# Row maxima of an attention kernel: from TensorE transposes to 32x32 transposes on VectorE

**Trace summary.** One profiled execution on the slowest core, in us unless ns is written; L12 is line 12 of the kernel. 1 busy time (PEld: TensorE's weight loads), 2 busy tenths in 40 slices (PEclk: granted clock), 3 DMA queues, 4 the chain that ended last, 5 costly groups with the idle time before them and its releaser, 6 DMA issues.

```text
span 202.2 us, 6308 instructions
## 1 busy us (share of the span) xinstructions
PE 190.5 (94%) x2503; PEld 160.7 (79%) x2503; DVE 143.7 (71%) x302; ACT 117.8 (58%) x274; POOL 81.6 (40%) x158
## 2 busy tenths in 40 slices
PE   6998999989999999999999999999999999999990
PEld 6997788877777788877788887878887988888880
DVE  2797989898899896779695778887356114740784
ACT  6655466756987887786584168867558414113300
POOL 8598698923471127021240501223613105520332
PEclk9999999999999999999999999999999999999998
DMA  6637334264414523004231000000000000000014
GB/s 165 243 83 202 94 93 122 55 163 114 155 31 109 155 86 84 3 8 137 76 95 52 20 5 6 5 2 6 0 5 5 3 3 0 0 0 0 5 59 148
DMA packets 14254, 13.13 MB, mean 65 GB/s; under 512 B 2352, under 2 KB 13456, under 8 KB 14224
## 3 DMA queue, kind: packets, MB, share of 16 engines
q1 hardware_dynamic: 9712, 9.17, 15.9%
q10 hardware_dynamic: 4512, 3.55, 6.5%
HBM read 5.13 MB, written 1.05 MB: 31 GB/s over the span
## 4 chain that ended last, share of the span: by engine, by line
PE 82%; DVE 10%; issue 2%; DMA 2%; ACTq 1%; POOL 1%; ACT 1%; POOLq 0%
PE ps L860 27%; PE ps L1030 14%; PE ps L980 12%; PE ps L894 9%; PE ps L854 8%; PE ps L885 6%; DVE mneg L771 6%; PE ps L923 6%; DMA qstack<-rotated_q 2%; DVE x2n L413 1%; ACTq L450 1%; DVE stats L689 1%; ACT probs L640 1%; DVE trig L395 0%; ACT oT L566 0%
## 5 line engine op out<-in xcount | busy, mean ns | idle before, releaser
L771 DVE TENSOR_REDUCE mneg<-ps 128x2 f32<-128x512 f32 x128 | 81.5, 683 | 17.3 <-PE ps L885 16.9
L640 ACT ACTIVATE probs<-ps 128x512 f32<-128x512 f32 x128 | 69.1, 596 | 16.5 <-PE ps L894 15.9
L894 PEld LDWEIGHTS ps<-qstack,kstack 32*128 32x128 f32 x576 | 33.6, 185 | 10.0 <-issue 9.3
L894 PE MATMUL ps<-qstack,kstack 32*128 32x128 f32 x576 | 40.7, 282 | 0.4 <-DMA qstack<-mT 0.4
L885 PE MATMUL ps<-kstack,qstack 32*128 32x256 f32 x288 | 36.6, 345 | 1.1 <-DMA qstack<-rotated_q 0.7
L980 PE MATMUL ps<-probs,vaug 128*32 128x128 f32 x1024 | 33.1, 275 | 0.2 <-DVE mneg L771 0.2
L1030 PE MATMUL ps<-down,trig 128*128 128x256 f32 x128 | 29.8, 381 | 0.4 <-DVE mneg L771 0.4
L860 PE MATMUL ps<-x2nT,up 128*128 128x256 f32 x128 | 30.2, 384 | 0.0
L980 PEld LDWEIGHTS ps<-probs,vaug 128*32 128x32 f32 x1024 | 26.4, 110 | 3.4 <-issue 1.5
L550 POOL TENSOR_SCALAR mnat<-mneg 128x8 fp32r<-128x8 f32 x28 | 6.1, 217 | 54.8 <-DVE mneg L771 54.5
L1030 PEld LDWEIGHTS ps<-down,trig 128*128 128x128 f32 x128 | 23.7, 190 | 3.5 <-issue 0.5
(11 more groups left out here) (97 smaller groups left out, 249.9 us busy)
## 6 DMA issues: line engine op xcount, KB each, us to landing
kstack<-hi_k SPq DMA_DIRECT2D x12, 128.0 KB, 2.7
qstack<-hi_q SPq DMA_DIRECT2D x9, 128.0 KB, 2.4
up<-in_L_ffn_up_w SPq DMA_DIRECT2D x2, 512.0 KB, 3.7
result<-x_sb SPq DMA_DIRECT2D x8, 128.0 KB, 1.9
down<-in_L_ffn_down_w SPq DMA_DIRECT2D x3, 256.0 KB, 3.0
...
```

The lines of the kernel that those rows point to most:

```text
L640: act.activation(probs[M % NPROBS][:, i, :, :, :], bg(("ST", M, i))[:].rearrange("p (s t n) -> p s t n", s=2, t=T), ACT.Exp, scale=SCALE). ...
L771: emptied(dve.tensor_reduce(mneg[M % NNEG][:, i, :], bg(("S", M, i))[:].rearrange("p (s k) -> p s k", s=2), AX.X, ALU.max, negate=True), ( ...
L894: return pe.matmul(bg(("ST", M, i))[:, at:at + P], keys[:, tile(k)], queries, start=(s == 0 and k == 0), stop=(s == 1 and k == 1))
```

**Starting point.**

| what | before |
|---|---|
| time, median of 3 runs | 204.3 us (203.97 to 205.15) |
| time of the profiled execution | 204.01 us |
| its span | 202.2 us |
| PE busy | 190.5 us (94%) |
| DVE busy | 143.7 us (71%) |
| ACT busy | 117.8 us (58%) |
| POOL busy | 81.6 us (40%) |
| granted TensorE clock, mean | 0.997 |
| PE share of the chain that ended last | 82% |
| DVE share of it | 10% |

**Task.**

```python
x = x + xattn(layernorm(x), ctx)     # 4 x 256 tokens, width 256, 32 heads of 8
x = x + ffn(layernorm(x))            # 256 -> 1024 -> 256, plus a routed expert product, layernorm at the end
# inside xattn, after the rotary turn of q and k:
logits = einsum('bqhd,bkhd->bhqk', q, k) / sqrt(8)
w = softmax(logits, axis=-1)         # needs the row maximum over the 256 keys
attn = einsum('bhqk,bkhd->bqhd', w, v)
return attn @ Wout + bout
```

**Modification.** For steps 4 to 31 the `MT` transpose on PE with its bank and the `aMT` copy on ACT are gone (28 of each). In their place DVE does `tr`: four transposes, each of a 32x32 block, from `mnat` (now 128x32, zeroed once at the start) into `mT` (now 32x128), and the DMA takes the first 16 rows of it. GpSimd's `mh` and the DMA stay. Steps 0 to 3 stay as they were. All five lists and the bank assignment are new. The number of `id` entries is 29 in both; on DVE `lo.k.0` and two of the eight `sq` squares are no longer in the list, and GpSimd has them.

```diff
+    SQUARE = 32
+    ON_PE = {e[1] for e in pe_order if e[0] == "MT"}
...
-        mnat = [sb(f"mnat{i}", [P, HG, 2, 2]) for i in range(2)]
-        mT = [sb(f"mT{i}", [2 * HG * 2, P], f32r) for i in range(2)]
+        mnat = [sb(f"mnat{i}", [P, SQUARE]) for i in range(2)]
+        mT = [sb(f"mT{i}", [SQUARE, P], f32r) for i in range(2)]
...
                 elif what == "sM":
-                    taken(sp, ("MT", M))
+                    if M in ON_PE:
+                        taken(sp, ("MT", M))
+                    else:
+                        sp.wait_ge(turned, NTH["tr", M])
...
-                        to, of = qstack[b][MROW::Q // 2], mT[M % 2][:].bitcast(f32)
+                        to, of = qstack[b][MROW::Q // 2], mT[M % 2][0:4 * HG, :].bitcast(f32)
...
                 elif what == "mh":
                     if M >= PLAIN + 2:
-                        filled(pool, ("MT", M - 2))
+                        if M - 2 in ON_PE:
+                            filled(pool, ("MT", M - 2))
+                        else:
+                            pool.wait_ge(turned, NTH["tr", M - 2])
...
+                for w in mnat:
+                    ins = dve.memset(w[:], 0.0)
...
+                elif what == "tr":
+                    M = e[1]
+                    dve.wait_ge(mnat_ready, NTH["mh", M])
+                    if M >= 2:
+                        dve.wait_ge(m_sent[M % 2], 16 * (M // 2))
+                    for j in range(P // SQUARE):
+                        part = slice(SQUARE * j, SQUARE * (j + 1))
+                        ins = dve.transpose(mT[M % 2][:, part].bitcast(f32), mnat[M % 2][part, :])
+                    ins.then_inc(turned, 1)
```

A stretch of the new DVE list, where `tr` stands among the reductions:

```diff
-rd.9.3 rd.10.2 rd.10.0 rd.10.3 rd.10.1 rd.11.3 nm2.0 rd.11.2 rd.11.1 rd.12.2 rd.11.0 rd.12.3 do.1 rd.12.1 rd.12.0
+tr.8 rd.9.2 dW.0 rd.10.3 bn2.0 rd.10.2 rd.10.1 tr.9 rd.11.2 nm2.0 rd.10.0 rd.11.3 rd.11.0 tr.10 rd.11.1 do.1 rd.12.2
```

More of the change, by code:

```diff
@@ L7 @@
 PE_ORDER = """
[L8 to L27, removed]
+id.3@0 id.3@0 id.3@0 id.3@0 id.3@0 cT.0@0 id.3@1 id.3@1 id.3@1 TR.0@1 K.0@2 id.3@3 xT.0.0@3 id.3@4 id.3@4 cT.1@4
@@ new lines @@
+V.0@5 xT.0.1@6 Q.0.0@7 id.3@0 TR.2@0 K.1@1 TR.1@2 id.3@3 Q.0.1@3 id.3@4 id.3@4 id.3@4 xT.1.0@4 B.0.2@75 B.0.4@62
+B.0.1@34 B.0.6@10 B.0.5@57 B.0.3@24 V.1@3 MT.0@6 id.3@4 cT.2@4 MT.1@2 Q.1.0@6 xT.2.0@7 id.3@3 B.2.8@3120 B.1.7@4576
+Q.2.0@0 MT.2@3 TR.3@2 K.2@5 MT.3@6 PV.0@4 B.3.9@7132 B.4.10@0654 id.3@2 B.5.11@2173 id.3@6 xT.3.0@6 B.6.12@4052
+id.3@7 B.7.13@7136 B.8.14@2405 Q.3.0@1 B.9.15@6435 PV.1@7 PV.3@0 PV.2@2 B.10.16@5610 id.3@7 o.0@7 id.3@3 id.3@3
+B.11.17@3420 B.12.18@6517 aT.0@4 PV.4@2 B.14.20@6154 B.13.19@0327 id.3@5 W.0@5 id.3@6 B.15.21@6430 PV.5@7
@@ new lines @@
+B.16.22@2540 id.3@6 B.17.23@6713 PV.6@2 PV.7@0 B.18.24@5172 x2T.0@4 id.3@0 o.1@0 B.19.25@3671 PV.8@5 B.20.26@4230
+aT.1@7 E.0@6 B.21.27@2073 W.1@4 PV.9@5 B.22.28@1270 id.3@3 B.24.30@3645 B.23.29@2017 PV.10@6 B.25.31@4352 PV.11@0
+B.26.32@6174 V.2@3 x2T.1@2 B.28.34@5041 PV.12@6 B.27.33@2731 up0.0@6 B.29.35@4732 PV.13@1 B.30.36@0562 B.31.37@7431
+E.1@6 up1.0@5 cT.3@0 o.2@2 B.32.38@7461 PV.14@5 B.34.40@3024 B.33.39@6751 PV.15@4 B.35.41@3056 B.36.42@1742 K.3@0
+V.3@3 up2.0@4 aT.2@0 B.37.43@3512 up3.0@4 o.3@1 B.39.45@3052 W.2@7 aT.3@6 B.38.44@4102 PV.17@6 PV.16@5 B.40.46@7104
@@ new lines @@
+dna.0@6 B.41.47@4730 PV.19@2 PV.18@1 B.42.48@0457 W.3@2 dnb.0 o.4@5 dna.1@0 aT.4@1 B.44.50@3427 PV.20@5 B.43.49@6312
+dnb.1 x2T.2@5 B.45.51@1342 B.46.52@6705 E.2@2 W.4@7 x2T.3@5 B.47.53@1462 B.48.54@0735 PV.21@1 PV.22@2 B.50.56@4615
+PV.23@7 B.49.55@3062 E.3@4 x2T.4@5 B.51.57@7013 PV.24@2 B.52.58@5467 B.53.59@1023 up0.1@6 B.54.60@7042 up2.1@1
+B.55.61@5620 PV.25@7 B.56.62@4310 PV.26@5 B.57.63@2714 up1.1@3 up3.1@0 o.5@6 B.58.64@4213 PV.27@0 B.60.0@62
+B.59.0@53 B.62.0@71 aT.5@4 o.6@0 dna.2@6 W.5@5 aT.6@2 B.61.0@07 B.63.0@43 B.64.0@15 PV.29@2 PV.28@0 PV.30@7 PV.31@3
@@ L28 @@
+x2T.5@5 W.6@4 dnb.2 up0.2@1 dna.3@5 o.7@0 dnb.3 up1.2@3 aT.7@2 E.4@7 up3.2@0 dna.5@4 W.7@5 x2T.6@2 E.5@1 up2.2@3
+dna.4@5 x2T.7@6 E.6@3 up1.3@2 dnb.4 up0.3@1 dnb.5 up2.3@6 up3.3@0 E.7@1 dna.6@2 dnb.6 dna.7@7 dnb.7
 """
 DVE_ORDER = """
-bn1.0.0 bn1.0.1 ang nm1.0.0 nm1.0.1 bn1.1.0 dK.k.0 pad.k.0 dQ.q.0.0 pad.q.0.0 lo.k.0 bn1.2.0 bn1.3.0 dQ.q.0.1 rd.0.2
-rd.0.3 rd.1.0 rd.1.3 rd.0.1 rd.0.0 rd.2.0 rd.2.3 rd.1.2 rd.1.1 rd.2.2 dQ.q.1.0 rd.2.1 dK.k.1 rd.3.2 rd.3.1 rd.3.0
-rd.3.3 dQ.q.2.0 dK.k.2 rd.4.2 rd.4.3 rd.4.0 rd.4.1 rd.5.3 rd.5.2 rd.5.1 rd.5.0 rd.6.3 pad.q.2.0 rd.6.0 pad.k.2
@@ L33 @@
-dQ.q.3.0 rd.6.1 rd.6.2 rd.7.2 rd.7.3 rd.7.1 rd.7.0 do.0 rd.8.2 rd.8.1 rd.8.3 rd.8.0 rd.9.1 rd.9.0 dW.0 bn2.0 rd.9.2
-rd.9.3 rd.10.2 rd.10.0 rd.10.3 rd.10.1 rd.11.3 nm2.0 rd.11.2 rd.11.1 rd.12.2 rd.11.0 rd.12.3 do.1 rd.12.1 rd.12.0
-dE.0 rd.13.2 rd.13.3 rd.13.1 rd.13.0 dW.1 rd.14.2 rd.14.1 rd.14.3 rd.14.0 rd.15.2 bn2.1 rd.15.3 rd.15.0 nm2.1
-rd.15.1 rd.16.1 rd.16.3 rd.16.2 rd.16.0 rd.17.2 rd.17.3 rd.17.0 rd.17.1 dE.1 rd.18.2 do.2 rd.18.3 rd.18.1 rd.18.0
-rd.19.0 rd.19.2 rd.19.3 rd.19.1 rd.20.3 rd.20.2 rd.20.0 dK.k.3 rd.20.1 rd.21.3 do.3 pad.k.3 sq1.0 rd.21.2 dW.2
@@ L38 @@
[L38 to L42, removed]
@@ L43 @@
-dy.4 yg.3 dE.6 fin.3 dy.5 sq0.3 dE.7 bn3.4 sq3.3 sq2.3 bn3.5 yg.5 yg.4 fin.5 fin.4 dy.6 bn3.6 yg.6 dy.7 bn3.7 fin.6
-yg.7 fin.7
+ang bn1.0.0 bn1.0.1 nm1.0.0 nm1.0.1 dK.k.0 pad.k.0 bn1.1.0 dQ.q.0.0 pad.q.0.0 bn1.2.0 bn1.3.0 dQ.q.0.1 dK.k.1 rd.0.1
+rd.0.0 rd.1.1 rd.0.3 rd.0.2 rd.1.0 rd.1.3 rd.1.2 rd.2.3 rd.2.0 rd.2.1 rd.2.2 dQ.q.1.0 rd.3.1 rd.3.0 rd.3.3 pad.q.1.0
+rd.3.2 dQ.q.2.0 dK.k.2 rd.4.3 rd.4.2 rd.4.1 rd.4.0 rd.5.2 rd.5.3 rd.5.1 rd.5.0 tr.4 rd.6.3 tr.5 rd.6.2 rd.6.1
+pad.k.2 rd.6.0 rd.7.3 dQ.q.3.0 rd.7.2 tr.6 rd.7.1 rd.7.0 do.0 tr.7 rd.8.2 rd.8.0 rd.8.3 rd.8.1 rd.9.0 rd.9.1 rd.9.3
@@ new lines @@
+tr.8 rd.9.2 dW.0 rd.10.3 bn2.0 rd.10.2 rd.10.1 tr.9 rd.11.2 nm2.0 rd.10.0 rd.11.3 rd.11.0 tr.10 rd.11.1 do.1 rd.12.2
+tr.11 rd.12.1 rd.12.0 rd.12.3 dE.0 rd.13.2 rd.13.3 dW.1 tr.12 bn2.1 rd.13.1 rd.13.0 rd.14.0 rd.14.1 tr.13 rd.14.2
+rd.14.3 rd.15.3 nm2.1 rd.15.2 rd.15.1 tr.14 rd.15.0 rd.16.1 tr.15 rd.16.0 rd.16.2 rd.16.3 rd.17.3 rd.17.2 rd.17.0
+rd.17.1 dE.1 tr.16 rd.18.3 tr.17 rd.18.2 do.2 rd.18.0 rd.18.1 rd.19.1 rd.19.2 rd.19.3 rd.19.0 tr.18 rd.20.0 dK.k.3
+rd.20.2 rd.20.1 tr.19 rd.21.2 pad.k.3 rd.21.3 rd.20.3 do.3 rd.22.3 tr.20 rd.22.2 dW.2 rd.21.0 rd.22.1 rd.22.0
@@ new lines @@
+rd.21.1 rd.23.3 tr.21 bn2.2 sq2.0 rd.23.0 rd.23.2 dW.3 rd.23.1 bn2.3 tr.22 do.4 nm2.2 dy.0 tr.23 rd.24.0 nm2.3
+rd.24.2 rd.24.3 rd.24.1 dy.1 rd.25.3 rd.25.1 rd.25.2 dE.2 rd.25.0 dW.4 tr.24 rd.26.3 rd.26.2 bn2.4 rd.26.1 rd.26.0
+tr.25 nm2.4 rd.27.1 tr.26 rd.27.0 rd.27.3 dE.3 rd.27.2 rd.28.2 rd.28.3 rd.28.0 rd.28.1 rd.29.2 tr.27 bn3.0 rd.29.1
+tr.28 rd.29.0 rd.29.3 rd.30.3 rd.30.2 rd.30.0 rd.30.1 rd.31.3 bn3.1 rd.31.2 tr.30 tr.29 do.5 rd.31.1 rd.31.0 yg.0
+tr.31 do.6 yg.1 dW.5 bn2.5 fin.1 nm2.5 do.7 dW.6 bn2.6 dy.3 sq1.2 fin.0 nm2.6 bn3.3 dW.7 dE.5 bn2.7 dy.2 dE.4 yg.3
@@ L45 @@
+nm2.7 bn3.2 sq2.2 yg.2 fin.2 dy.4 bn3.4 dE.6 sq0.3 yg.4 fin.3 sq3.3 sq2.3 dE.7 fin.4 dy.5 bn3.5 dy.6 bn3.6 yg.5 yg.6
+fin.5 fin.6 dy.7 bn3.7 yg.7 fin.7
 """
 ACT_ORDER = """
-ldx.0.0 ldpos probe ldwq ldx.3.0 stackk.0 acT.0 sin.0 wpermk axT.0.0 aTR.0 wpermq sin.1 axT.0.1 sc.k.0.6 hi.k.0
-sc.q.0.0.7 sc.k.0.1 aTR.2 axT.1.0 aV.0 aTR.1 acT.1 hi.q.0.1 sc.q.0.1.3 ldc.2 sc.k.0.0 exptab aV.1 aMT.0 sc.q.0.1.4
-axT.2.0 aMT.1 sc.q.0.1.0 aTR.3 acT.2 ex.0.0 ex.0.1 ldvec.0 hi.q.1.0 hi.k.1 ex.0.3 ex.0.2 aMT.2 aMT.3 axT.3.0 ex.1.1
@@ L50 @@
[L50 to L64, removed]
@@ L65 @@
-aup0.2 aup2.2 ax2.6 ax2.7 aup0.3 aE.5 aup1.3 aup2.3 aE.6 aup3.3 aE.7
+ldpos ldx.0.0 probe ldwq ldx.1.0 acT.0 sin.0 wpermk sin.1 aTR.0 wpermq axT.0.0 ldc.2 hi.k.0 acT.1 sc.k.0.7 aV.0
+axT.0.1 sc.q.0.0.7 exptab aTR.1 lddown.0 axT.1.0 aTR.2 stackk.0 ldvec.0 hi.q.0.1 sc.k.0.1 aMT.0 aV.1 sc.k.0.5 aMT.1
+sc.q.0.1.5 acT.2 axT.2.0 sc.k.0.3 ex.0.2 sc.k.0.0 ex.0.1 ex.0.0 ldexpert.0 ex.0.3 aMT.2 aTR.3 aMT.3 hi.q.1.0 hi.k.1
+aPV.0 ex.1.1 ex.1.0 ex.1.3 ex.1.2 ex.2.0 ex.2.1 axT.3.0 ex.2.2 ex.2.3 ex.3.1 sc.k.1.0 ex.3.3 sc.k.1.5 ex.3.0
@@ new lines @@
+hi.q.2.0 ex.3.2 ldexpert.1 ex.4.0 lddown.3 aPV.3 aPV.1 ex.4.1 aPV.2 ex.4.3 ex.4.2 ex.5.1 ex.5.2 ex.5.3 aaT.0 ex.5.0
+aPV.4 ex.6.2 ex.6.1 ex.6.0 hi.k.2 ex.7.1 ex.7.0 aPV.5 ex.6.3 ex.7.2 ex.7.3 sc.k.2.0 ex.8.1 aPV.6 sc.k.2.4 aPV.7
+ex.8.0 ex.8.3 ex.8.2 ax2.0 ex.9.0 ldup.1 ex.9.1 ex.9.3 aaT.1 ex.9.2 aPV.8 ldup.0 ex.10.0 ex.10.1 aE.0 aPV.9 ex.10.3
+ex.10.2 ex.11.3 ex.11.2 ex.11.0 ex.11.1 aPV.10 ex.12.0 ex.12.1 hi.q.3.0 aPV.11 ex.12.3 ex.12.2 ax2.1 aV.2 aPV.12
+ex.13.1 ex.13.0 ex.13.3 ex.13.2 aup0.0 ex.14.1 ex.14.0 aPV.13 ex.14.3 ex.14.2 ex.15.0 ex.15.1 aE.1 aup1.0 acT.3
@@ new lines @@
+ex.15.3 ex.15.2 aPV.14 ex.16.2 ex.16.3 ex.16.0 ex.16.1 aPV.15 ex.17.1 ex.17.0 sc.q.3.0.1 sc.q.3.0.4 aV.3 ex.17.2
+aup2.0 ex.18.0 aaT.2 ex.18.1 ex.17.3 hi.k.3 aup3.0 ex.19.1 sc.q.3.0.2 aaT.3 sc.k.3.5 ex.18.3 ex.18.2 aPV.17 sc.k.3.1
+ex.19.2 ex.19.0 sc.k.3.3 ex.19.3 ex.20.0 aPV.16 ex.20.1 aPV.19 sc.k.3.4 ex.20.2 aPV.18 ex.20.3 ex.21.2 aaT.4 aPV.20
```

(39 more changed lines are left out.)

**Forecast.** The prediction took TensorE to bound the attention stage, with VectorE a close second. From 204.3 us it took off 5.0 us for TensorE's transposes and added 2.5 us for waits on VectorE: 201.8 us, range 198.8 to 205.5 us.

**After the run.** Change in run time: +0.69%.

| what | before | after |
|---|---|---|
| time, median of 7 runs each | 204.3 us (203.78 to 205.15) | 205.82 us (205.13 to 206.47) |
| time of the profiled execution | 204.01 us | 205.63 us |
| its span | 202.2 us | 203.8 us |
| last transposed-score matmul starts at | 154.3 us | 154.1 us |
| from there to the end of the span | 47.9 us | 49.7 us |

The ratio after to before is 1.0069, with a 95% interval of 1.0043 to 1.0095.

The account below looks back on a forecast made before the run.

Parts of the forecast that it names:

- TensorE sets the pace, VectorE is a close second: Between 40 and 152 us TensorE is busy 107.75 of 112 us and VectorE 88.30, so TensorE bounds the stage.
- Back to back a small VectorE instruction costs an estimated 0.11 us, 12 us for 112: The 112 block transposes add 12 us to VectorE, less about 2.3 us for two squares and a low part leaving it.
- TensorE gains 5.0 us: Taking 28 transposes off TensorE saves 4.3 us of work and 0.7 us of waiting before them.
- the term for the waits: Of 1.5 us in which TensorE stood before the 28 transposes for reductions, about half, 0.7 us, is gained.
- the one for the work: The 28 transposes leaving TensorE save 0.15 us each, 4.3 us, as most of each one's 273 ns overlaps its neighbours.
- Waits for reductions behind a transpose cost 2.5 us: In VectorE stretches over 90% full, bursts wait for reductions standing behind a transpose: 2.5 us, half of TensorE's gain.
- 3.5 us over 3 us of room in one stretch: From 45 to 70 us, eight steps add 3.5 us to VectorE where some 3 us were free.
- The slower way named: Block transposes cost 192 ns each, 21.5 us in all; VectorE, busy 108 us of the stage, sets the pace: 206.5 us.
- Slower by over 0.5%: Whole kernel: chance 0.21, against 0.62 for faster by over 0.5% and 0.17 for within 0.5%.

**Why the prediction was wrong.**

**The cause.** VectorE has no room for four transposes in each of the 28 steps. They hold it for 0.83 us a step, 22.2 us in all, and the reductions behind them, which free the score banks that TensorE needs, come later. With one transpose of four, the same kernel took 199.74 us, with two 200.05 us, with all four 205.82 us. From one to four the span grew by 5.9 us: TensorE's busy time by 4.7 us (188.6 to 193.3) and its idle time by 1.2 us. The busy time grew in the score matmuls, whose unions (the time in which at least one of a kind runs) went from 41.7 to 45.1 us and from 36.4 to 40.4 us with their means at 282 to 284 and 345 to 350 ns: they ran less side by side. With one ahead of the signal to the DMA and three useless ones behind it the kernel took 206.24 us, so it is the time they hold VectorE, not a longer way from the maxima to the score rows.

**"TensorE sets the pace, VectorE is a close second": right for the kernel before, and too little was made of it.** From 37.2 to 154.2 us VectorE was busy 92.4 of 117 us before and 107.0 us after. Its share of the chain that ended last went from 10% to 27%, and that of TensorE from 82% to 58%.

**"Back to back a small VectorE instruction costs an estimated 0.11 us, 12 us for 112": the step that failed.** I had rows of small instructions of the same width at 192 ns before me and took 0.08 us off each for overlap, for which the prediction names no row. The trace of before shows about as much between reductions (two in 1.29 us where one takes 0.69). The four transposes of a step show none between each other: 198 ns each, four in 0.83 us, 22.2 us in all, nearly twice the term. A single transpose does overlap what stands around it: with one in a step, the reduction behind started 0.12 us after it, with two 0.34 us, with four 0.77 us (medians). So 0.11 us was about right for one between reductions and wrong for three of every four. What keeps them apart isn't shown: they are the same operation, and each reads from another first partition (0, 32, 64, 96), where the reductions all start at 0. The Trainium skill, "VectorE: DVE Perf Modes", section "The TRN2 errata — SBUF-src ops pay a fixed extra latency per instruction", says of a latency of each instruction that reads SBUF that "a single large tile pays it once; many small tiles pay it per-tile". The runs here agree in so far as the cost goes by the instruction: one on 128x32 took 200 ns and one on 32x32 took 198 ns, so the four squares pay four times for what one instruction over all partitions does once. No run here tells that latency from the rest of the 198 ns.

**"TensorE gains 5.0 us": half of it came.** The kernel before with its 28 transposes taken out and nothing put in took 201.51 us against 203.88 us, ratio 0.9888 (0.9863 to 0.9914), 2.4 us. In the spans it was 2.7 us: TensorE's busy time fell by 2.1 us, 0.08 us for each transpose and not the 0.15 us of a transpose among others of its kind, and its idle time by 0.6 us, about the 0.7 us of the forecast. So the term for the waits held, and the one for the work was twice too large.

**"Waits for reductions behind a transpose cost 2.5 us": undersized.** Between one transpose of four and all four lie 6.1 us, and nearly all of it in the last two (5.8 us). Slack took up the first two. (These times are of different rounds, between which the kernel before moved by up to 0.5 us.) I had spread the load evenly over the stage and counted it as 3.5 us over 3 us of room in one stretch; it was a load of 0.83 us a step on an engine that had some 0.9 us a step free (24.6 us over 28 steps). I read the result as room that lies between other waits and so isn't usable to the last microsecond; the runs show the steep rise, not where in a step the room lay.

**The slower way named was the one that came, though not in every part.** It had the transposes at 192 ns each, VectorE busy 108 us of the stage from 40 to 152 us, VectorE setting the pace with its waits for GpSimd, and a time of 206.5 us. Measured were 198 ns, 103.7 us in that stretch (88.3 before), waits for GpSimd of 0.4 us in front of transposes, and 205.8 us. VectorE did not set the pace throughout: reductions and transposes held 38% of the chain between 37.2 and 154.2 us, all matmuls about as much. The prediction gives no sum that leads from 108 to 206.5 us, and it left out what the new lists gained, so that the time came this close is in part luck. Slower by over 0.5% stood at 0.21, and 206.5 us lay outside the range given. The 192 ns rested on rows that were there, while the 0.11 us rested on none, so it deserved more than that.

**The new lists were not priced.** The change also put every engine's work in a new order. The spans of four kernels, split at the start of the last transposed-score matmul, show what that did:

| kernel | to there | from there to the end |
|---|---|---|
| before | 154.3 us | 47.9 us |
| the kernel before, its 28 transposes taken out | 151.6 us | 47.9 us |
| the new lists, one transpose of four | 148.2 us | 49.7 us |
| the change | 154.1 us | 49.7 us |

The lines that the split rests on, in the order of the rows:

```profile
L894 PE MATMUL ps<-qstack,kstack x576: 213/271/373, 27.4 to 154.3; 32*128 32x128 f32 x192
L908 PE MATMUL ps<-qstack,kstack x576: 214/270/373, 27.6 to 151.6; 32*128 32x128 f32 x192
L912 PE MATMUL ps<-qstack,kstack x576: 216/270/372, 25.9 to 148.2; 32*128 32x128 f32 x192
L912 PE MATMUL ps<-qstack,kstack x576: 215/271/372, 26.0 to 154.1; 32*128 32x128 f32 x192
```

From the second to the third row the lists shorten the first part by 3.4 us, with one transpose per step on VectorE already in, and lengthen the second by 1.8 us. Some of both is work that moved: in the second part of the change 88 down-product matmuls are left where 80 were before, 20.7 us of TensorE for 18.4 us, and TensorE stands 0.5 us for a square on GpSimd. The balance is -2.7 for the transposes off TensorE, -3.4 + 1.8 for the lists, +5.9 for the other three transposes: +1.6 us, which is the span's change from 202.2 to 203.8 us. That the lists have no other cost isn't shown alone: a kernel with them and the transposes back on TensorE came out at 248.66 us for places and banks of my own choice, and so says nothing about them.
